# Probabilities times values with one 512-column matmul for two of the three products, and row sums taken by ScalarE

**Profile.** The page is one execution under the profiler, slowest core; times in us unless marked ns, Lnnn a source line. Parts: engine busy times, 40 slices in busy tenths (PEclk is TensorE's granted clock), DMA queues, the critical chain, the costliest instruction groups (busy, mean ns, idle before and its releaser), DMA issues.

```text
span 1486.6 us, 24033 instructions
## 1 busy us (share of the span) xinstructions
PE 1460.9 (98%) x9421; PEld 1327.1 (89%) x9421; DVE 1030.6 (69%) x1681; ACT 787.6 (53%) x951; POOL 835.7 (56%) x1097
## 2 busy tenths in 40 slices
PE   8999999999999999999999999999999999999997
PEld 6889989999898998989999898998989999899986
DVE  7567776767767667776776767677675777767574
ACT  5564654646556464654646556465564646546341
POOL 3564637556374673637656375673646746375553
PEclk9999999999999999999999999999999999999999
DMA  5312412223121332403214122231303224121220
GB/s 191 81 34 43 128 27 75 71 57 114 36 76 60 71 100 43 123 19 73 86 48 124 29 71 72 65 106 44 100 29 82 89 44 128 25 75 44 57 86 29
DMA packets 86060, 106.16 MB, mean 71 GB/s; under 512 B 9390, under 2 KB 77372, under 8 KB 85948
## 3 DMA queue, kind: packets, MB, share of 16 engines
q1 hardware_dynamic: 85920, 104.63, 25.0%
q10 hardware_dynamic: 28, 0.01, 0.0%
HBM read 20.72 MB, written 16.78 MB: 25 GB/s over the span
## 4 chain that ended last, share of the span: by engine, by line
PE 91%; DMA 2%; DVE 2%; ACT 2%; SPq 1%; issue 1%; POOL 1%; POOLq 0%
PE ps L889 22%; PE ps L1075 15%; PE ps L927 8%; PE ps L928 8%; PE ps L907 7%; PE ps L909 7%; PE ps L908 7%; PE ps L873 2%; PE ps L874 2%; PE ps L875 2%; PE ps L935 2%; PE ps L856 2%; PE ps L857 2%; PE ps L859 2%; PE ps L840 2%; DMA prob<-prob 2%
## 5 line engine op out<-in xcount | busy, mean ns | idle before, releaser
L322 POOL TENSOR_TENSOR ptl<-pt,pth 128x512 fp32r<-128x512 f32 x256 | 327.1, 1299 | 188.3 <-ACT pth L460 188.3
L907 PE MATMUL ps<-vh,pth 128*128 128x258 f32 x1024 | 293.6, 287 | 2.9 <-POOL ptl L322 2.9
L340 POOL TENSOR_TENSOR xin<-xin,ys 128x256 f32<-128x256 f32 x128 | 94.6, 740 | 353.4 <-DVE ys L668 353.3
L909 PE MATMUL ps<-vh,ptl 128*128 128x258 f32 x1024 | 288.9, 282 | 0.0
L908 PE MATMUL ps<-vl,pth 128*128 128x256 f32 x1024 | 288.4, 282 | 0.0
L460 ACT ACTIVATE pth<-pt 128x1024 fp32r<-128x1024 f32 x128 | 135.8, 1061 | 251.2 <-DVE pt L615 251.1
L927 PE MATMUL ps<-sgn,gh 128*128 128x256 f32 x1024 | 248.6, 284 | 6.1 <-DVE gl L650 6.1
L928 PE MATMUL ps<-sgn,gl 128*128 128x256 f32 x1024 | 248.5, 284 | 0.0
L609 DVE TENSOR_REDUCE nmax<-ps 128x1 f32<-128x1024 f32 x128 | 156.5, 1223 | 120.1 <-PE ps L889 120.1
L447 ACT ACTIVATE prob<-ps,nmax 128x1024 f32<-128x1024 f32 x128 | 142.8, 1115 | 181.6 <-DVE nmax L609 181.4
L615 DVE STREAM_TRANSPOSE pt<-prob 128x1024 f32<-128x1024 f32 x128 | 158.8, 1241 | 67.4 <-DMA prob<-prob 67.2
(11 more groups left out here) (116 smaller groups left out, 2798.0 us busy)
## 6 DMA issues: line engine op xcount, KB each, us to landing
prob<-prob SPq DMA_DIRECT2D x512, 128.0 KB, 3.1
xin<-in_L_attn_x_dram SPq DMA_DIRECT2D x32, 512.0 KB, 4.5
out_dram<-xin SPq DMA_DIRECT2D x31, 512.0 KB, 3.8
w1s<-in_L_ffn_w_dram SPq DMA_DIRECT2D x1, 1024.0 KB, 10.0
w2s<-in_L_ffn_w_dram SPq DMA_DIRECT2D x1, 1024.0 KB, 12.0
mask_bc<-mask_dram SPq DMA_DIRECT2D x1, 512.0 KB, 7.1
out_dram<-xin SPq DMA_DIRECT2D x1, 384.0 KB, 2.4
wk<-in_L_attn_Wk_dram SPq DMA_DIRECT2D x1, 256.0 KB, 4.8
```

The costliest lines, as they stand in the source:

```text
L322: pool.tensor_tensor(ptl[:, q % P_SLOTS, half(n)], pt[:, q % P_SLOTS, half(n)], pth[:, q % P_SLOTS, half(n)].bitcast(F32), ALU.subtract).t ...
L907: pe.matmul(with_sum, pth[:, q % P_SLOTS, tile(j)], vh[:, j, 0:D + 2], start=j == 0, stop=False)
L909: last = pe.matmul(with_sum, ptl[:, q % P_SLOTS, tile(j)], vh[:, j, 0:D + 2], start=False, stop=j == T - 1)
```

**Old kernel.**

| what | value |
|---|---|
| time, median of three runs | 1491.53 us (1489.79 to 1492.05) |
| profiled execution: span from the first to the last instruction | 1486.6 us |
| mean granted TensorE clock (share of full speed) | 0.995 |
| TensorE matmuls, busy | 1460.9 us (98%) |
| VectorE, busy | 1030.6 us (69%) |
| ScalarE, busy | 787.6 us (53%) |
| GpSimd, busy | 835.7 us (56%) |
| share of TensorE in the chain that ended last | 91% |
| the three matmul lines of `weigh_values` (L907, L908, L909) | 293.6, 288.4 and 288.9 us busy, 1024 each |

**Computes.**

```python
def attn(x, Wq, bq, Wk, bk, Wv, bv, Wo, bo):
    Q, K, V = x @ Wq.T + bq, x @ Wk.T + bk, x @ Wv.T + bv
    scores = einsum('bqd,bkd->bqk', Q, K) / sqrt(d)
    scores = scores * gaussian_mask(S)            # over the keys
    out = einsum('bqk,bkd->bqd', softmax(scores), V)
    return out @ Wo.T + bo

def ffn(x, w1, b1, w2, b2):                       # H = 1024
    h = gelu(einsum('bsd,hd->bsh', x, binarize(w1)) + b1, approximate=False)
    return einsum('bsh,dh->bsd', h, binarize(w2)) + b2

x = x + attn(layernorm(x), Wq, bq, Wk, bk, Wv, bv, Wo, bo)
x = x + ffn(layernorm(x), w1, b1, w2, b2)
```

**Patch.** The heads and remainders of the values lie side by side in one buffer `vs`, 512 columns per tile of keys. One matmul multiplies the head of the probabilities with both, into the two halves of a PSUM bank; the remainder of the probabilities times the values' heads is added into the first half. VectorE adds both halves to x, each scaled with the reciprocal of the row sum. The row sums come from the accumulator of ScalarE's exponentials, are brought into the order of the output rows by four small transfers per tile, and the reciprocal reads them from SBUF.

```diff
-PAD = 88
-V_ROW = 272
+PAD = 200
...
+        rsum = sb("rsum", [P, T])
+        rsum_t = sb("rsum_t", [P, T])
...
-        vh = sb("vh", [P, T, V_ROW], F32R)
...
-        vl = sb("vl", [P, T, D], F32R)
+        vs = sb("vs", [P, T, 2 * D], F32R)
...
                     sp.dma_start(regrouped(q)[i * QUAD:(i + 1) * QUAD, :],
                                  exps(q)[:, i * (S // 4):(i + 1) * (S // 4)]).then_inc(p_back[q % QUEUED], 16)
+                for i in range(P // QUAD):
+                    sp.dma_start(rsum_t[i * QUAD:(i + 1) * QUAD, q:q + 1],
+                                 rsum[i:P:P // QUAD, q:q + 1]).then_inc(sums_back[q % QUEUED], 16)
...
-                    act.activation(vh[:, 2 * k:2 * k + 2, 0:D], two(ps[:, QV_BANK + k, :]), ACT.Copy).then_inc(vh_set, 1)
+                    act.activation(vs[:, 2 * k:2 * k + 2, 0:D], two(ps[:, QV_BANK + k, :]), ACT.Copy).then_inc(vh_set, 1)
...
-                               bias=nmax[:, q:q + 1]).then_inc(exp_set, 1)
+                               bias=nmax[:, q:q + 1], accum_out=rsum[:, q:q + 1]).then_inc(exp_set, 1)
...
-                    dve.tensor_tensor(vl[:, 2 * k:2 * k + 2], two(ps[:, QV_BANK + k, :]),
-                                      vh[:, 2 * k:2 * k + 2, 0:D].bitcast(F32), ALU.subtract).then_inc(vl_set, 1)
+                    dve.tensor_tensor(vs[:, 2 * k:2 * k + 2, D:2 * D], two(ps[:, QV_BANK + k, :]),
+                                      vs[:, 2 * k:2 * k + 2, 0:D].bitcast(F32), ALU.subtract).then_inc(vl_set, 1)
...
                 bank = OUT_BANK + q % 2
-                dve.wait_ge(pv_summed, T * b + q + 1)
-                dve.reciprocal(rinv[:, q:q + 1], ps[:, bank, D:D + 1]).then_inc(rinv_set, 1)
+                dve.wait_ge(sums_back[q % QUEUED], 64 * ((T * b + q) // QUEUED + 1))
+                dve.reciprocal(rinv[:, q:q + 1], rsum_t[:, q:q + 1]).then_inc(rinv_set, 1)
                 dve.wait_ge(rinv_set, T * b + q + 1)
                 dve.wait_ge(xbias_added, T * b + q + 1)
+                dve.wait_ge(pv_summed, T * b + q + 1)
                 dve.scalar_tensor_tensor(out=xin[s][:, q, :], in0=ps[:, bank, 0:D], scalar=rinv[:, q:q + 1],
+                                         in1=xin[s][:, q, :], op0=ALU.mult, op1=ALU.add).then_inc(xa_set, 1)
+                dve.wait_ge(xa_set, T * b + q + 1)
+                dve.scalar_tensor_tensor(out=xin[s][:, q, :], in0=ps[:, bank, D:2 * D], scalar=rinv[:, q:q + 1],
                                          in1=xin[s][:, q, :], op0=ALU.mult, op1=ALU.add).then_inc(x1_set, 1)
...
+                both = ps[:, OUT_BANK + q % 2, :]
                 bank = ps[:, OUT_BANK + q % 2, 0:D]
-                with_sum = ps[:, OUT_BANK + q % 2, 0:D + 2]
                 for j in range(T):
                     if j == TH:
                         pe.wait_ge(ptl_set, N2 * (T * b + q + 1))
-                    pe.matmul(with_sum, pth[:, q % P_SLOTS, tile(j)], vh[:, j, 0:D + 2], start=j == 0, stop=False)
-                    pe.matmul(bank, pth[:, q % P_SLOTS, tile(j)], vl[:, j, :], start=False, stop=False)
-                    last = pe.matmul(with_sum, ptl[:, q % P_SLOTS, tile(j)], vh[:, j, 0:D + 2], start=False, stop=j == T - 1)
+                    pe.matmul(both, pth[:, q % P_SLOTS, tile(j)], vs[:, j, :], start=j == 0, stop=False)
+                    last = pe.matmul(bank, ptl[:, q % P_SLOTS, tile(j)], vs[:, j, 0:D], start=False, stop=j == T - 1)
```

More of the change, by code:

```diff
@@ L179, in preln_attention_ffn @@
         p_back = [sem(f"p_back{k}") for k in range(QUEUED)]
+        sums_back = [sem(f"sums_back{k}") for k in range(QUEUED)]
         stats2, aggr2, vareps2, rstd2_set, xn2_set, b2_added = (
@@ L183, in preln_attention_ffn @@
             sem(n) for n in ("x2_turned", "x2h_set", "x2l_set", "hidden", "gelu_set", "gh_set", "gl_set"))
-        ffn_summed, ffn_scaled, y_set, table_loaded, sums_set, nmr2_set = (
-            sem(n) for n in ("ffn_summed", "ffn_scaled", "y_set", "table_loaded", "sums_set", "nmr2_set"))
+        ffn_summed, ffn_scaled, y_set, table_loaded, xa_set, nmr2_set = (
+            sem(n) for n in ("ffn_summed", "ffn_scaled", "y_set", "table_loaded", "xa_set", "nmr2_set"))
         block = ctx.enter_context(nc.Block())
@@ L555, in batch @@
                 head(b + 1)
-            act.wait_ge(consts_set, 2)
-            act.activation(vh[:, :, D:D + 2], ones[:, 0:2 * T].rearrange("p (t k) -> p t k", t=T),
-                           ACT.Copy).then_inc(sums_set, 1)
             head(0)
@@ L896, in weigh_values @@
                     pe.wait_ge(vl_set, VG * (b + 1))
-                if b == 0 and q == 0:
-                    pe.wait_ge(sums_set, 1)
                 pe.wait_ge(ptl_set, N2 * (T * b + q) + 1)
```

**Estimate beforehand.** TensorE, busy 98% of the span, was taken to bound the kernel. From 1491.5 us, 7.9 us of matmul savings came off and 3.9 us of waiting was added: 1487.5 us, between 1482 and 1497.

**Effect.** Run time went up by 0.76%.

The changed kernel takes 1502.26 us (1500.22 to 1503.94, 4 runs) against 1491.66 us (1489.79 to 1492.05, 4 runs) for the kernel before on the same chip: a ratio of 1.0076 with a 95% interval of 1.0061 to 1.0090. It is slower by 10.6 us, clear of the measurement, and outside the range of the prediction. The profiled execution of after has a span of 1499.6 us, 13.0 us more than before's. In every run the time lies 1.8 or 1.9 us above the span, so the profiled execution of before, at 1486.6 us, was about 3 us shorter than its median run, and that of after about 1 us: some 2 of the 13.0 us belong to the choice of executions.

What follows compares the result with a forecast made beforehand.

Steps and rivals of the forecast that it cites:

- The place: VectorE's work from the transpose at 717.10 to the next queries' remainder, for which TensorE already waited; claimed to have no room.
- 0.65 us a batch: Extra wait before the next queries' remainder: half a microsecond of addition, 0.2 us of read, a little off, in 15 batches.
- 0.40 of that off again: Sums' transfers delay the stores, maybe freeing the last probabilities' transfer; expected to give back most of 0.65 us, leaving 0.25.
- 3.9 us: Loss added to the whole kernel's time for the 0.25 us a batch expected to remain of TensorE's wait.
- seemed to fall into idle time: VectorE's added work mostly falls into idle time, as its 1.03 us wait before the transpose at 717.10.
- the 0.26 us of its one batch: TensorE's existing wait for the next queries' remainder, between 721.13 and 721.51, 0.26 us more than a pitch.
- 7.9 us: Saving on TensorE over 128 tiles, 0.06 us each: two of each three narrow matmuls become one wide, 2.79 instead of 2.85.
- all columns stay: In the probabilities' matmuls on TensorE, columns stay and only the cost of starting a matmul goes.
- only the accumulator read, 0.22 us: ScalarE's added accumulator read behind each exponential, 0.22 us, mostly falling into idle time.
- The warned-of side: Nothing given back before the next queries' remainder: 9.8 us more waiting and 1.9 us savings lost, 1495.3 us; slower had chance 0.25.

**Why the prediction was wrong.**

**The main cause.** The kernel became slower because VectorE's second addition stands twice, for tiles 4 and 5 of each batch, in an unbroken run of VectorE's work on which TensorE waits: from the transpose of tile 6's probabilities to the remainder `ql` of the next batch's queries. With the second addition left out for those two tiles of the first 15 batches alone, 30 of 128 additions, the kernel took 1490.8 us beside 1491.4 us for the kernel before; with it kept for those 30 alone, 1500.9 us. The full change took 1502.3 us beside 1491.7. In the trace, the stage of TensorE that ends with this wait grew from 2.92 to 3.54 us a batch.

Put together from the runs, each against the kernel before that ran beside it: the new matmuls alone gave 5.5 us, the second additions took 10.0, and the row sums on top of them 6.0, which makes 10.5 us more; 10.6 were measured.

**The place was right, its price was not.** The prediction named this wait and worked out 0.65 us a batch from one addition, the accumulator read and a little off; the trace after shows 0.62. But it then took 0.40 of that off again, on the idea that the sums' transfers, issued ahead of the stores, would free the transfer of the last tile's probabilities and let VectorE start its transpose earlier. This is the step that failed. Nothing came back: the last tile's probabilities land 11.20 us behind the start of that tile's scores, where they landed 11.19 us behind it before (means of 13 batches), with 5.20 instead of 5.30 us from the first issue to the last landing. And VectorE now reaches that transpose late by its own work and waits for the transfer in only 2 of 15 batches, so an earlier landing would have had little to give. Leaving the transfers of the row sums out made the changed kernel faster, not slower, by 4.4 us: it then took 1496.4 us beside 1490.2 for the kernel before, a loss of 6.2 instead of 10.6. The prediction's sum also counts 3.9 us for 15 times 0.25, which is 3.75; nothing hangs on that.

**Why this reading was tempting.** It rested on one batch, in which the transpose waited 1.03 us for its DMA, so that the addition of tile 4 seemed to fall into idle time and only that of tile 5 counted. That batch was no typical one. In the kernel before, this wait runs from none to 1.28 us; in 9 of the 14 batches from the second to the fifteenth it is 0.31 us or less. This is VectorE's timeline in a batch that has none:

```profile
1070.21 1.25 DVE L615 STREAM_TRANSPOSE pt<-prob 128x1024 f32<-128x1024 f32 x1 [1.04 <-DMA prob<-prob]
...
1075.99 1.24 DVE L615 STREAM_TRANSPOSE pt<-prob 128x1024 f32<-128x1024 f32 x1
...
1079.51 1.40 DVE L596 SCALAR_TENSOR_TENSOR ql<-ps,ccol,qh 128x512 fp32r<-128x512 f32 x2
```

Here 9.30 us pass from the first transpose to `ql`, with no pause at the second. After the change the same stretch takes at least 10.31 us in every batch: two additions of 0.48 us, each with the step to the next instruction, 1.04 us together. TensorE had stood only 0.06 us a batch there before on average (2.92 us with a floor of 2.85), and over 0.1 us in 3 of these 14 batches; the prediction took the 0.26 us of its one batch for the rule. In the other batches there was room: with both additions and no row sums the stage mostly took 3.15 us, 0.34 over its floor of 2.81, so by this estimate some 0.7 of the 1.04 us fell into it. The two errors, one addition too few and a standing wait in place of that room, nearly cancelled in the gross figure: that 0.65 came so near 0.62 is luck.

**The matmuls gave 5.5 of 7.9 us.** Forecast were 0.06 us a tile, 7.9 us in all, from the distances of two starts, 0.119 us for a narrow matmul and 0.230 for a wide one. A tile's products went from 2.85 to 2.81 us, 0.04 saved, and the scores and queries behind them became slower, 2.76 to 2.785 us. With the new matmuls alone, no second addition and no row sums, the kernel took 1484.7 us, 5.5 us less than before (ratio 0.9967, 0.9953 to 0.9980). The term had the right sign; its slip was to price a narrow and a wide matmul in alternation, and what follows them, by runs of one width. Nor did all columns stay: the two columns of ones went from two of each three narrow matmuls, 4 of 772 columns. The Trainium skill, TensorE: Matmul & The Clock Gate, section "Back-to-back issue gap", gives N / 2.4 + 2.5 ns as the gap of an isolated warm matmul, 109 ns for 256 columns and 216 for 512, and about 131 ns at 512 columns for a sustained stream; the stream in this trace has 119 and 230, nearer the isolated gap and above it. An estimate by that page's formula, 2.5 ns for each of 1024 matmuls saved and 1.7 us for the 4096 columns of ones, is 4.3 us; the runs show 5.5.

**Row sums are not free either.** The prediction counted only the accumulator read, 0.22 us; it measures 0.19. Taken out one after the other, the transfers gave 4.4 us (1502.3 to 1496.4, each against its own kernel before) and the read another 1.6 (to 1494.8, where the two intervals still overlap), both with the second additions in place, while without those the two together cost 3.0 us (1484.7 to 1487.8). One part of this comes in every batch: the probabilities of tile 6, whose landing starts the unbroken stretch, land 10.74 us behind the start of their scores with the row sums and 10.51 without (before: 10.48), and a batch takes 90.33 us with them and 90.11 without. With one addition about the same delay, 10.53 to 10.79 us, made a batch longer by only 0.13 us (89.59 to 89.71). That VectorE has no slack left to take the delay up fits this; it was not tried by itself.

**The ends.** The prediction had no term for the first and the last batch. In the profile the first scores start 1.95 us later and the first batch grew by 1.7 us. Both go along with the sums' transfers: in the four profiled kernels that have them the first scores start at 35.7 to 36.9 us and the first batch takes 97.0 to 99.3 us, in the other four at 34.9 to 35.5 and 93.6 to 95.9. Why the first scores start later stays open. The last two batches grew by 3.6 us. Of those, 2.7 us are the first two rows of the last feed-forward part: after a wait of 2.88 us TensorE ran them at a granted clock of 0.53, its lower level of 1.2 GHz for nearly the whole stretch, where the kernel before had 1.00 at the same place. View by windows, kernel after (us, busy time of the engines with instruction counts, then granted clock, DMA share, GB/s):

```profile
1464.10:1470.60 6.50, 6.50 (x32) 6.50 (x33) 2.29 (x6) 0.00 (x0) 2.89 (x6) 0.53 0.00 0
```

and kernel before:

```profile
1453.70:1457.50 3.80, 3.79 (x32) 3.80 (x32) 1.82 (x5) 0.00 (x0) 1.79 (x5) 1.00 0.00 0
```

The 32 matmuls took 6.6 us instead of 3.9. That this comes of the change is not shown. In the eight profiled kernels the same 32 matmuls ran in part at the lower level behind waits of 2.54, 2.88, 3.11, 3.60 and 3.62 us, and at 1.00 behind 1.70, 2.38 and 2.59 us, and the fastest kernel of all, with the new matmuls alone, is among the first (3.11 us, granted clock 0.70). The length of the wait alone does not decide it either, as 2.54 us brought the lower clock and 2.59 did not.

**The warned-of side.** The way to end slower that the prediction named, nothing given back, came nearer the truth (1495.3 us) than the sum, but was too low by 7 us. It stood on a wait of 9.8 us and 1.9 us of lost savings, 11.7 together, where the second additions and the row sums cost 10.0 and 6.0; that is 4.3 us of the 7, and the matmuls' smaller gain, 5.5 us instead of 7.9, is another 2.4.

**What to carry to other kernels.**

An engine that is busy for only 70% of the span can still have a stretch without a single pause that ends in the wait of the bottleneck; work added to it is paid for there, here with 0.58 us a batch (3.54 in place of 2.96) for two additions of 1.04 us together, and hardly elsewhere, here with 1.8 us for 98 of 128 additions, so look for the place and not for the share. Read such a stretch in several batches before taking its idle time as room: an idle time that a DMA ended varies from batch to batch, here from none to 1.28 us. The Trainium skill, Perfetto Trace Analysis, section "Optimization Strategy", says to find the gaps on the most contended engine within the regime of interest and which instruction's semaphore ends them; the trace agrees, as the gap ahead of the third of the next batch's four groups of queries, which `ql` ended 16 times for 11.2 us in all, led to the two additions. Price a new order of matmuls of different widths with some loss also for what runs after it.

**What the runs showed of the hardware.**

A 512-column matmul alternating with a 256-column one takes 0.351 us a pair, hardly more than the two apart (0.230, and 0.119 among the narrow ones before or 0.120 in the feed-forward rows), and twelve 512-column matmuls behind such a sequence take 2.785 us instead of 2.757. It is seen with the row sums and without them, with the second addition and without it, and only behind these sequences: the scores among the feed-forward rows take 2.748 us before and after. What causes it stays open.

Four transfers of 32 row sums each, 0.1 KB apiece, hold the sync engine's queue for 2.51 us, as long as the four that move 128 KB each. Timeline of the sync engine's queue, kernel after:

```profile
612.34 2.51 SPq L253 DMA_DIRECT2D rsum_t<-rsum  x4
615.23 2.51 SPq L250 DMA_DIRECT2D prob<-prob  x4
```

That is 0.63 us of issue for each DMA, at 0.1 KB as at 128 KB: with the row sums the queue is held for 5.0 of the 5.6 us that a tile takes.
